# Two output banks of a mixture-of-experts kernel, divided by item instead of by output half

### What does this kernel compute?

```python
def _gemma_mlp(x, gate_w, up_w, down_w):
    g = jnp.einsum('bsh,hi->bsi', x, gate_w)
    u = jnp.einsum('bsh,hi->bsi', x, up_w)
    return jnp.einsum('bsi,ih->bsh', jax.nn.gelu(g, approximate=True) * u, down_w)

# x: (8, 256, 256) f32; 8 experts of width 1024; hidden 256; rank 16
# layer 0: a base linear map and eight mixed low-rank maps
out = jnp.einsum('btc,oc->bto', x, W_base) + b_base
h = jnp.einsum('btc,erc->bter', x, As)
lora = jnp.einsum('bter,eor,be->bto', h, Bs, cond_8)
x = x + out + lora * 2.0
# layer 1: top 2 of 8 experts per item (by cond_8), and a shared one
rw = jax.nn.softmax(cond_8, axis=-1)
w, sel = jax.lax.top_k(rw, 2)
w = w / w.sum(axis=-1, keepdims=True)
...
moe = sum over experts of dense_w[:, e] * _gemma_mlp(x, gate[e], up[e], down[e])
x = x + moe + _gemma_mlp(x, shared_gate, shared_up, shared_down)
```

### What does the change do?

PSUM bank i and tile y[i] now belong to item i of the pair, and hold both output halves of it side by side. A routed step's down products all go to one bank; only the first product of a bank is marked as a start. A shared step's down products, formerly three matmuls of 512 columns for each output half, become three of 256 columns for each half and each item, with the same weights loaded for each item anew. VectorE's residual for the first item waits for the last step that adds to it (step 22 of 24) instead of for the last step; each item is stored as one DMA, whose rows are 1 KB pieces in two halves instead of 2 KB pieces.

```diff
--- before.py
+++ after.py
@@ -68,6 +68,8 @@
     for j in range(CHUNKS):
         KINDS += [(True, j)] + [(False, j * PER_S + i) for i in range(PER_S)]
 
+    LAST_OF_FIRST_ITEM = max(s for s, (is_shared, n) in enumerate(KINDS) if is_shared or n < 2 * QUARTERS)
+
     ctx = ExitStack()
     with ctx:
         def sb(name, shape, dt=F32):
@@ -107,14 +109,14 @@
         gelu = sb("gelu", [P, 2, PT])
         hid = sb("hid", [P, 2, PT])
         hid_hi, hid_lo = sb("hid_hi", [P, HB, PT], F32R), sb("hid_lo", [P, HB, PT], F32R)
-        y = sb("y", [P, KH, PT])
+        y = sb("y", [P, ITEMS, IC])
 
         def bank(name):
             return ctx.enter_context(nc.psum_tensor(name, [P, PT], F32))
 
         gate_ps = [bank(f"gate_ps{i}") for i in range(2)]
         up_ps = [bank(f"up_ps{i}") for i in range(2)]
-        out_ps = [bank(f"out_ps{m}") for m in range(KH)]
+        out_ps = [bank(f"out_ps{i}") for i in range(ITEMS)]
         l0_ps = [bank(f"l0_ps{i}") for i in range(ITEMS)]
 
         small_loaded = sem("small_loaded")
@@ -145,9 +147,8 @@
         gate_ready, up_ready, gelu_done = sem("gate_ready"), sem("up_ready"), sem("gelu_done")
         hid_done, hid_hi_done, hid_lo_done = sem("hid_done"), sem("hid_hi_done"), sem("hid_lo_done")
         down_done = sem("down_done")
-        out_ready = sem("out_ready")
         y_done = sem("y_done")
-        y_stored = [sem(f"y_stored{m}") for m in range(KH)]
+        y_stored = [sem(f"y_stored{i}") for i in range(ITEMS)]
 
         x_v = x.rearrange("(b k p) t -> p (b k) t", p=P, k=KH)
         outT_v = outT.rearrange("(k p) t -> p k t", p=P)
@@ -194,9 +195,10 @@
                 sp.dma_start(s_raw[:], shared[j * P:(j + 1) * P, :]).then_inc(s_loaded, 16)
 
             def store_y(it):
-                for m in range(KH):
-                    sp.wait_ge(y_done, it * KH + (m + 1))
-                    sp.dma_start(outT_v[:, m, cols(it * PT, PT)], y[:, m, :]).then_inc(y_stored[m], 16)
+                for i in range(ITEMS):
+                    sp.wait_ge(y_done, it * ITEMS + (i + 1))
+                    sp.dma_start(outT_v[:, :, cols(it * PT + i * T, T)], y[:, i, :].rearrange("p (m t) -> p m t", t=T)) \
+                      .then_inc(y_stored[i], 16)
 
             def load_pair(it, first=False, last=False):
                 for r in range(ROUTED):
@@ -230,8 +232,8 @@
                 load_pair(it)
             load_pair(PAIRS - 1, last=True)
             store_y(PAIRS - 1)
-            for m in range(KH):
-                sp.wait_ge(y_stored[m], 16 * PAIRS)
+            for i in range(ITEMS):
+                sp.wait_ge(y_stored[i], 16 * PAIRS)
 
 
         @block.gpsimd
@@ -434,17 +436,15 @@
                 dve.wait_ge(w_hi_done, it * ROUTED + (r + 1))
                 lo_part(w_lo[:, r % SPLIT, :], w_raw[:, r % RAW, :], w_hi[:, r % SPLIT, :]).then_inc(w_lo_done, 1)
 
-            def residual(it, m):
-
-                if m < KH - 1:
-                    dve.wait_ge(out_ready, it * (KH - 1) + (m + 1))
+            def residual(it, i):
+
+                if i < ITEMS - 1:
+                    dve.wait_ge(down_done, it * STEPS + LAST_OF_FIRST_ITEM + 1)
                 else:
                     dve.wait_ge(down_done, it * STEPS + STEPS)
                 if earlier(it):
-                    dve.wait_ge(y_stored[m], 16 * it)
-                nc.vector.tensor_tensor(y[:, m, :].rearrange("p (i t) -> p i t", t=T),
-                                        out_ps[m][:].rearrange("p (i t) -> p i t", t=T), x1_pair(x1, it, m),
-                                        ALU.add).then_inc(y_done, 1)
+                    dve.wait_ge(y_stored[i], 16 * it)
+                nc.vector.tensor_tensor(y[:, i, :], out_ps[i][:], x1_item(x1, it, i), ALU.add).then_inc(y_done, 1)
 
             def pair(it, first=False, last=False):
                 for s, (is_shared, n) in enumerate(KINDS):
@@ -460,8 +460,8 @@
                                                              ALU.mult, ALU.mult)
                     ins.then_inc(hid_done, 1)
                     if s == LAG - 1 and not first:
-                        for m in range(KH):
-                            residual(it - 1, m)
+                        for i in range(ITEMS):
+                            residual(it - 1, i)
                     if is_shared:
                         if first and n + 1 < CHUNKS:
                             shared_part(n + 1)
@@ -514,18 +514,18 @@
             with dve.Fori(1, PAIRS - 1) as it:
                 pair(it)
             pair(PAIRS - 1, last=True)
-            for m in range(KH):
-                residual(PAIRS - 1, m)
+            for i in range(ITEMS):
+                residual(PAIRS - 1, i)
 
 
         @block.tensor
         def _(pe):
-            def product(out, w, x, start, stop):
+            def product(out, w, x, start, stop, shared_bank=False):
 
                 (wh, wl), (xh, xl) = w, x
-                nc.tensor.matmul(out, wl, xh, start=start, stop=False)
-                nc.tensor.matmul(out, wh, xl, start=False, stop=False)
-                return nc.tensor.matmul(out, wh, xh, start=False, stop=stop)
+                nc.tensor.matmul(out, wl, xh, start=start, stop=False, skip_group_check=shared_bank)
+                nc.tensor.matmul(out, wh, xl, start=False, stop=False, skip_group_check=shared_bank)
+                return nc.tensor.matmul(out, wh, xh, start=False, stop=stop, skip_group_check=shared_bank)
 
             def lora(it):
 
@@ -611,23 +611,20 @@
                 pe.wait_ge(hid_hi_done, it * STEPS + (s + 1))
                 pe.wait_ge(hid_lo_done, it * STEPS + (s + 1))
                 if is_shared:
-                    hi, lo, parts, width, at = s_hi[:, n, :], s_lo[:, n, :], 1, PT, 0
+                    hi, lo = s_hi[:, n, :], s_lo[:, n, :]
+                    products = [(i, 0, slice(i * T, (i + 1) * T)) for i in range(ITEMS)]
                 else:
-                    i = n // (2 * QUARTERS)
-                    hi, lo, parts, width, at = w_hi[:, n % SPLIT, :], w_lo[:, n % SPLIT, :], QC, T, i * T
-                for m in range(KH):
+                    hi, lo = w_hi[:, n % SPLIT, :], w_lo[:, n % SPLIT, :]
+                    products = [(n // (2 * QUARTERS), c * CW, slice(c * T, (c + 1) * T)) for c in range(QC)]
+                for i in sorted({i for i, _, _ in products}):
                     if s == 0 and earlier(it):
-                        pe.wait_ge(y_done, it * KH + (m + 1 - KH))
-                    for c in range(parts):
-                        w = slice(c * CW + DOWN + m * P, c * CW + DOWN + (m + 1) * P)
-                        h = slice(c * width, (c + 1) * width)
-                        ins = product(out_ps[m][:, at:at + width], (hi[:, w], lo[:, w]),
-                                      (hid_hi[:, s % HB, h], hid_lo[:, s % HB, h]), s == 0,
-                                      s == STEPS - 1 and c == parts - 1)
-                    if m == KH - 1:
-                        ins.then_inc(down_done, 1)
-                    elif s == STEPS - 1:
-                        ins.then_inc(out_ready, 1)
+                        pe.wait_ge(y_done, it * ITEMS + (i + 1 - ITEMS))
+                    for m in range(KH):
+                        for _, at, h in [one for one in products if one[0] == i]:
+                            w = slice(at + DOWN + m * P, at + DOWN + (m + 1) * P)
+                            wide = (hi[:, w], lo[:, w]), (hid_hi[:, s % HB, h], hid_lo[:, s % HB, h])
+                            ins = product(out_ps[i][:, m * T:(m + 1) * T], *wide, s == 0 and m == 0, False, shared_bank=True)
+                ins.then_inc(down_done, 1)
 
             def pair(it, first=False, last=False):
                 for s in range(STEPS):
```

### Where does the old version spend its time?

How to read it: one execution, slowest core, us unless ns; L and a number is a source line. 1 busy time by engine, 2 the same in 40 slices (tenths; PEclk the granted TensorE clock), 3 DMA queues, 4 the chain that set the end, 5 groups by cost and what they waited for, 6 DMA issues and landing times.

```text
span 433.0 us, 8037 instructions
## 1 busy us (share of the span) xinstructions
PE 422.3 (98%) x3054; PEld 395.0 (91%) x3054; DVE 282.7 (65%) x369; ACT 230.1 (53%) x302; POOL 4.9 (1%) x9
## 2 busy tenths in 40 slices
PE   6899999999999999999999999999999999999995
PEld 4899999999999999999999999999999999999995
DVE  6898684876667476576567847477656656665552
ACT  5686574555556445464545645346554544555431
POOL 3100000000000000000000000000000000000000
PEclk9999999999999999999999999999999999999999
DMA  4774442283444344124545323424334444332001
GB/s 156 309 254 164 180 182 88 97 324 117 156 137 152 127 145 147 66 81 148 195 145 173 103 99 110 145 81 145 136 100 149 167 146 147 95 124 74 2 0 50
DMA packets 14077, 58.62 MB, mean 135 GB/s; under 512 B 1377, under 2 KB 3681, under 8 KB 14049
## 3 DMA queue, kind: packets, MB, share of 16 engines
q1 hardware_dynamic: 14048, 58.24, 38.7%
HBM read 56.14 MB, written 2.10 MB: 134 GB/s over the span
## 4 chain that ended last, share of the span: by engine, by line
PE 96%; DVE 1%; DMA 1%; ACT 0%; issue 0%; SPq 0%
PE out_ps L528 10%; PE out_ps L527 10%; PE gate_ps L526 10%; PE out_ps L526 10%; PE gate_ps L527 10%; PE gate_ps L528 10%; PE up_ps L527 10%; PE up_ps L526 10%; PE up_ps L528 10%; PE l_ps L526 1%; PE l_ps L527 1%; PE l_ps L528 1%; DMA x_in<-x 1%; DVE x L420 0%; DVE prob L366 0%
## 5 line engine op out<-in xcount | busy, mean ns | idle before, releaser
L387 DVE TENSOR_TENSOR w_lo<-w_raw,w_hi 128x1536 fp32r<-128x1536 f32 x64 | 112.2, 1753 | 4.8 <-ACT w_hi L289 4.7
L296 ACT ACTIVATE gelu<-gate_ps 128x512 f32<-128x512 f32 x96 | 57.2, 596 | 102.0 <-PE gate_ps L528 102.0
L289 ACT ACTIVATE w_hi<-w_raw 128x1536 fp32r<-128x1536 f32 x64 | 94.7, 1480 | 0.1
L459 DVE SCALAR_TENSOR_TENSOR hid<-gelu,route_w,up_ps 128x512 f32<-128x512 f32 x64 | 47.8, 746 | 71.3 <-PE up_ps L528 45.3
L308 ACT ACTIVATE hid_hi<-hid 128x512 fp32r<-128x512 f32 x96 | 60.6, 631 | 61.4 <-DVE hid L456 43.2
L387 DVE TENSOR_TENSOR hid_lo<-hid,hid_hi 128x512 fp32r<-128x512 f32 x96 | 66.0, 687 | 19.0 <-ACT hid_hi L308 19.0
L528 PE MATMUL out_ps<-hid_hi,w_hi 128*128 128x256 f32 x256 | 72.2, 282 | 0.0
L527 PE MATMUL out_ps<-hid_lo,w_hi 128*128 128x256 f32 x256 | 72.0, 281 | 0.0
L526 PE MATMUL out_ps<-hid_hi,w_lo 128*128 128x256 f32 x256 | 72.0, 281 | 0.0
L526 PE MATMUL gate_ps<-x_hi,w_lo 128*128 128x256 f32 (+1 forms) x256 | 71.4, 279 | 0.1
L527 PE MATMUL gate_ps<-x_lo,w_hi 128*128 128x256 f32 (+1 forms) x256 | 71.1, 278 | 0.0
(11 more groups left out here) (78 smaller groups left out, 616.4 us busy)
## 6 DMA issues: line engine op xcount, KB each, us to landing
w_raw<-experts SPq DMA_DIRECT2D x64, 768.0 KB, 4.4
s_raw<-shared SPq DMA_DIRECT2D x8, 384.0 KB, 3.2
x_in<-x SPq DMA_DIRECT2D x4, 512.0 KB, 4.8
outT<-y SPq DMA_DIRECT2D x8, 256.0 KB, 2.9
small_in<-small SPq DMA_DIRECT2D x1, 293.0 KB, 2.8
base<-base_wT SPq DMA_DIRECT2D x1, 256.0 KB, 4.3
```

The lines of the kernel that those rows point to most:

```text
L289: nc.scalar.activation(w_hi[:, r % SPLIT, :], w_raw[:, r % RAW, :], ACT.Copy).then_inc(w_hi_done, 1)
L296: nc.scalar.activation(gelu[:, s % 2, :], gate_ps[s % 2][:], ACT.Gelu_apprx_tanh) \
L387: return nc.vector.tensor_tensor(out, value, hi.bitcast(F32), ALU.subtract)
L459: ins = nc.vector.scalar_tensor_tensor(hid[:, s % 2, :], gelu[:, s % 2, :], w, up_ps[s % 2][:], ALU.mult, ALU.mult)
```

### How fast was the old version?

| | before |
|---|---|
| time, median of 3 (us) | 435.54 (435.39 to 442.0) |
| span of the profiled execution (us) | 433.0 |
| mean granted TensorE clock | 0.998 |
| TensorE matmuls busy | 422.3 us (98% of the span), 3054 instructions |
| TensorE weight loads busy | 395.0 us (91%) |
| VectorE / ScalarE busy | 282.7 us (65%) / 230.1 us (53%) |
| DMA | 58.62 MB, 135 GB/s mean |

### What did the forecast say?

The prediction took TensorE to bound the kernel and summed 435.5 us before + 1.5 for the split - 0.1 at the end = 436.9 us, range 435.0 to 438.8, with 0.97 for a time within 2%.

### What happened to the run time?

The edit hardly moved the run time (+0.32%).

| | before | after |
|---|---|---|
| time, median (us) | 435.46 (20 runs) | 437.09 (20 runs) |
| ratio to before | | 1.0032, 95% interval 1.0021 to 1.0044 |
| span of the profiled execution (us) | 432.99 | 433.96 |
| start of the last matmul (us) | 428.01 | 430.29 |
| from there to the end of the span (us) | 4.97 | 3.66 |

What follows compares the result with a forecast made beforehand.

Steps and rivals of the forecast that it cites:

- TensorE bounds the kernel: Whole kernel: TensorE matmuls cover 422.3 of 433.0 us and 96% of the chain; VectorE (65%) and ScalarE (53%) have room.
- The split costs about 1.5 us: Shared steps' down products: 192 of 512 columns become 384 of 256; 2.3 us by last-step distances, taken as some 1.5.
- The routed products' new bank costs nothing: Routed steps' down products: they keep their number and size and change only the bank; no cost was added.
- Little moves at pair borders: Pair borders: the last residual waits for the last step as before; no row shows TensorE waiting for it.
- The end of the kernel, between -0.3 and +0.2 us, taken as -0.1: Behind the last matmul: first residual earlier, second no sooner, last store alone but in 1 KB pieces; -0.1 us in the sum.
- The sum: Whole kernel: 435.5 us before, + 1.5 for the split, - 0.1 at the end, giving 436.9 us.
- The rival, 431 us: Down products: split halves and 768 routed ones at 0.114 us, routed from 0.120 by staying in one bank, saving 4.6 us.

### Why was the prediction right?

The prediction was 436.9 us, in a range of 435.0 to 438.8; measured were 437.09, and a ratio of 1.0032 to the kernel before. The main cause of the slowdown is the split of the shared steps' down products: 192 matmuls of 512 columns took 44.00 us of TensorE's time, and 384 of 256 columns take 45.48 us, 1.48 us more on an engine that makes up 96% of the chain.

**TensorE bounds the kernel: right.** The chain's shares are unchanged, and VectorE and ScalarE kept their times within 0.1 us.

**The split costs about 1.5 us: right and shown as to its cause, its size partly by luck.** The prediction took 0.228 us for a wide product (512 columns) and 0.120 for a narrow one (256) from the last steps, found 2.3 us, and lowered it to 1.5 because narrow ones in the middle of the kernel might be nearer. It had no row for that. Over the whole kernel they are 0.2292 and 0.1184, so 1.48 us. With the split alone, and the banks, residuals and stores left by output half, the same products took 45.47 us in all, and the kernel 437.63 us (ratio 1.0059, interval 1.0039 to 1.0079). Its time rose by 2.6 us (1.7 to 3.4), which is more than the split, and the rest was not tied to a cause. The Trainium skill, "TensorE: Matmul & The Clock Gate", section "Back-to-back issue gap", gives 262 cycles for an isolated matmul of 256 columns and 518 for one of 512 at the full clock; an estimate from these is that two narrow ones cost 6 cycles or 2.5 ns more than a wide one. Here it was 1.48 us / 192 = 7.7 ns, and the measurement decides.

**The routed products' new bank costs nothing: right.** They took 91.04 us before and 91.04 after. With the PSUM banks handed out in another order, no distance between matmuls changed either.

**Little moves at pair borders: right.** TensorE waits three times in the profile after, as in that of before, and all three waits are before 16 us, in the first pair.

**The end of the kernel, between -0.3 and +0.2 us, taken as -0.1: mis-sized.** The prediction had the last store travelling alone as a gain, and took it as nearly used up by the 1 KB pieces. From the last matmul's start to the end, the kernels with two close stores in 2 KB pieces took 4.20 to 4.24 us in eight of nine profiles and the changed kernel 3.66 and 3.68, so -0.5 us. With or without a store close in front, the last store's packets were through at almost the same time, 2.88 to 2.92 us and 2.85 to 2.86 us behind the last matmul's start. What differs is the wait from its last packet to its landing: 0.82 to 0.87 us with 2 KB pieces, 0.35 us with 1 KB pieces, and 0.34 us also where the first item's last store was held back until the second residual, so that two stores of 1 KB pieces left together. That run's tail was 4.43 us, but because its first store left 0.7 us later than in the kernel before. So the gain goes with the shape of the store, the very thing that was to cost something. What in the shape brings it no run shows, and none has a lone last store in 2 KB pieces. The 4.97 us of the first profile of before, in which the DMA traffic trickled on for 1.2 us, did not come back when that kernel was run once more (4.20 us). Comparing just the first two traces would have credited the change with 1.3 us.

**The sum.** 1.48 - 0.5 = +1.0 us, within the measured +0.9 to +1.9. The remaining 0.4 us to the middle of that interval are not explained. The prediction's +1.4 met that middle because it had the end of the kernel 0.4 us too long, as much as the unexplained rest; that is luck.

**The rival, 431 us, did not happen, but its price was real.** It had the narrow down products come from 0.120 to 0.114 us, the distance of the gate and up products. It named the wrong cause: not the bank, nor the start of a sum, nor the columns of the weights, but the tile of the moving operand. When the gate and up products were given another tile as input, theirs went from 0.1143 to 0.1200 us and the kernel, in one run, to 445.34 us. When the hidden tiles were moved by 192 bytes in SBUF in the kernel before, the narrow down products went from 0.1185 to 0.1136 us and the kernel to 432.49 us (ratio 0.9940, interval 0.9919 to 0.9962), the fastest of this study.

### What carries over to other kernels?

Where TensorE is the chain, cost a split of matmuls by the distance between starts at each width, summed over the kernel, and not by durations or busy time: 0.0077 us for each of 192 products was all of this change's cost that the traces show. Divide the stretch behind the last matmul at the store's issue, its last packet and its landing before naming a cause: a run with both stores together seemed to show that a lone last store gains 0.5 us, and these three times put the gain behind the last packet, where it went with the store's shape. One item's last store in 1 KB pieces, with the last steps in idle banks of an earlier stage, ended 3.46 us behind the last matmul's start without splitting anything. Compare the distances of like matmuls on different tiles: a difference of 4% on equal shapes was worth more than the whole change, and a pad of 192 bytes removed it.

### What did the runs show of the hardware?

- The place of a moving fp32r operand in SBUF changes the distance between matmuls. With hid_hi and hid_lo 32 bytes behind a multiple of 256, as the weight tiles are, 256-column products stood 0.1185 us apart and 512-column ones 0.2292; 224 bytes behind, 0.1136 and 0.2327. So the offset that is better for narrow ones is worse for wide ones, and there a wide product (0.2327) costs more than two narrow ones (0.2273): an estimate from these distances is that with the pad the split would gain 192 x 0.0054 = 1.0 us instead of costing 1.48. That was not run, and whether it is the offset itself or its relation to the weights' offset stays open.
- The time from a store's last packet to its landing differed with its shape. One item, each partition's data in two 1 KB pieces: 0.35 us for the last store of the changed kernel, and again 0.35 us for the second of two stores 0.7 us apart at its second and third pair border. One output half of both items, each partition's data in one 2 KB piece: 0.82 to 0.87 us for the last store in eight profiles, 0.77 to 0.80 us at those borders in both profiles of the kernel before.
- DMA traffic can trickle on behind the last store: 1.2 us at 10 to 31 GB/s in one profile of the kernel before, and at 10 GB/s, with gaps, for 1.4 us with three stores at the end; in the eight other profiles with two close stores of 2 KB pieces the tail shows none of it (4.20 to 4.24 us).
- The granted clock in the half-idle first 16 us differed from run to run of the same kernel (1.00 in both stretches of 4 us from 8 us on, or 0.72 and 0.85). With the lower one the last matmul started 1.4 us later, and the matmuls of that first stretch (warm-up and layer 0) account for it: 26.3 and 27.8 us between their starts over the kernel.
